# Edge coefficients made in the first attention pass and loaded by chunk, in a two-layer graph network

**Trace summary.** How to read it: one execution, slowest core, us unless ns; L and a number is a source line. 1 busy time by engine, 2 the same in 40 slices (tenths; PEclk the granted TensorE clock), 3 DMA queues, 4 the chain that set the end, 5 groups by cost and what they waited for, 6 DMA issues and landing times. The chain is left out here.

```text
span 6909.7 us, 131642 instructions
## 1 busy us (share of the span) xinstructions
PE 4529.4 (66%) x26486; PEld 3376.8 (49%) x26486; DVE 5897.9 (85%) x15548; ACT 3507.9 (51%) x11229; POOL 4766.9 (69%) x4814
## 2 busy tenths in 40 slices
PE   4666667677777666666677777742556666666668
PEld 3555555556666545555556665631323333333336
DVE  4677888889999867788888999987888899999996
ACT  5333334444444223333344444446667777778885
POOL 2577777777777257777777777724777777777772
PEclk7788999999999978998999999976999999999999
DMA  5433333333333343333333333323222222222222
GB/s 203 142 101 101 103 103 103 102 104 102 104 104 103 91 133 102 102 103 102 102 102 102 103 104 103 104 88 119 57 59 58 59 58 59 59 59 59 59 59 86
DMA packets 311498, 650.57 MB, mean 94 GB/s; under 512 B 94408, under 2 KB 169687, under 8 KB 309450
## 3 DMA queue, kind: packets, MB, share of 16 engines
q0 software_dynamic: 217104, 581.09, 29.7%
q1 hardware_dynamic: 82394, 48.94, 2.4%
q10 hardware_dynamic: 11232, 12.47, 0.7%
HBM read 571.58 MB, written 70.59 MB: 93 GB/s over the span
## 5 line engine op out<-in xcount | busy, mean ns | idle before, releaser
L823 POOL DMA_INDIRECT e_kv<-kv,e_idx x3126 | 3111.1, 995 | 967.1 <-issue 915.9
L1451 PE MATMUL m_agg<-m_vals,m_oh 128*128 128x352 f32 x3708 | 1272.8, 481 | 923.5 <-DVE m_vals L1507 923.3
L823 POOL DMA_INDIRECT m_hv<-h_planar,m_idx x1563 | 1527.4, 977 | 484.0 <-issue 463.2
L985 PE MATMUL e_agg<-e_vals,e_ohf 128*128 128x136 f32 x7488 | 1259.6, 308 | 458.5 <-DVE e_vals L1140 413.8
L1451 PEld LDWEIGHTS m_agg<-m_vals,m_oh 128*128 128x128 f32 x3708 | 666.7, 193 | 1529.3 <-issue 1260.8
L985 PEld LDWEIGHTS e_agg<-e_vals,e_ohf 128*128 128x128 f32 x7488 | 1032.2, 203 | 640.6 <-ACT e_vals L1052 409.3
L1063 ACT ACTIVATE e_qw<-e_q_ps 128x12 f32<-128x12 f32 x1248 | 240.0, 192 | 2123.0 <-DVE e_prod L1123 2112.0
L975 PE MATMUL e_q_ps<-qtab,e_ohT 128*128 x7488 | 1168.8, 297 | 26.9 <-ACT e_ohT L1038 26.5
L1123 DVE TENSOR_TENSOR e_prod<-e_kv,e_q_ps 128x384 f32<-128x384 f32 x1248 | 681.3, 546 | 464.7 <-SPq L794 401.2
L975 PEld LDWEIGHTS e_q_ps<-qtab,e_ohT 128*128 128x128 f32 x7488 | 1051.1, 209 | 41.4 <-issue 40.0
L964 PE MATMUL e_ohT_ps<-ident_b,e_oh 128*128 128x128 bf16 x3744 | 451.6, 233 | 807.0 <-DVE e_oh L1108 804.4
(11 more groups left out here) (180 smaller groups left out, 5486.1 us busy)
## 6 DMA issues: line engine op xcount, KB each, us to landing
e_kv<-kv,e_idx POOLq DMA_INDIRECT x3126
kv<-n_kvs POOLq DMA_DIRECT2D x28, 896.0 KB, 4.9
m_hv<-h_planar,m_idx POOLq DMA_INDIRECT x1563
n_xin<-x_p SPq DMA_DIRECT2D x28, 448.0 KB, 4.1
skip<-n_kvs POOLq DMA_DIRECT2D x28, 448.0 KB, 5.6
n_sin<-skip SPq DMA_DIRECT2D x28, 448.0 KB, 4.9
slot_coef<-o_co SPq DMA_DIRECT2D x5, 2496.0 KB, 7.8
m_co<-slot_coef ACTq DMA_DIRECT2D x78, 156.0 KB
```

The source lines that it names most:

```text
L823: pool.indirect_dma_start(out=ring[:, s, :], out_offset=None, in_=table, in_offset=bass.IndirectOffsetOnAxis(ap=idx[:, q * RING * C + s:q ...
L985: last = pe.matmul(agg[:, ch % 2, 0:OW], ohf[:, ch % 2, r, :], vals[:, ch % 2, r, :], start=(r == 0), stop=(r == C - 1))
L1451: last = pe.matmul(agg[:, ch % 2, 0:MW], oh[:, ch % 2, r, :], vals[:, ch % 2, r, :], start=(r == 0), stop=(r == C - 1))
```

**Starting point.**

| what | value |
|---|---|
| median of 3 runs | 6897.51 us |
| profiled execution | 6911.34 us, span 6909.7 us |
| mean granted TensorE clock | 0.925 |
| VectorE busy | 5897.9 us (85%), 15548 instructions |
| GpSimd busy | 4766.9 us (69%), 4814 instructions |
| TensorE busy | 4529.4 us (66%), 26486 matmuls |
| ScalarE busy | 3507.9 us (51%), 11229 instructions |
| gathers of the attention passes | 3126, 995 ns mean |
| gathers of the message pass | 1563, 977 ns mean |

**Task.**

```python
edge_index = jnp.stack([src, dst])
h = jnp.maximum(_layernorm(x, axis=-1), 0.0)
x = x + _L0_gnn_ref(h, edge_weight, ..., edge_index)      # two _transformer_conv layers
h = jnp.maximum(_layernorm(x, axis=-1), 0.0)
x = x + _L1_gnn_ref(h, edge_index, edge_attr_9, w0, w1, w2, w3, w4)
...
# _transformer_conv: softmax over the edges of each destination
kj = k[src] + e
vj = v[src] + e
alpha = jnp.einsum('ehc,ehc->eh', q[dst], kj) / sqrt(C)
...
out = segment_sum(vj * w, dst) + x @ Ws + bs
...
# _L1_gnn_ref: tensor product of x[src] with the attributes, summed by destination
for k, (i1, i2, io) in enumerate(_INSTR):
    seg = einsum('uvw,ijk,eui,evj->ewk', weights[k], _W3J[k], x1s, x2s) * _NORM[k]
    out = out.at[:, e:f].add(...)
out = segment_sum(summand, dst) / sqrt(10)
```

**Patch.** The attributes are laid out by chunk before the launch. The first attention pass loads those of 24 tiles (8 chunks) per group, makes their 13 coefficients with 13 ScalarE copies and 2 VectorE operations in the first 66 of 78 groups, and stores them by chunk. `step_tables` no longer gathers, transposes or multiplies attributes; ScalarE takes over its weight copy. The message pass keeps the coefficients of 16 chunks in SBUF, in the same slots as the gathered rows, and SyncE loads them by halves of the ring (66 transfers, not 78 on ScalarE's queue), asking 10 chunks ahead instead of 3 when it returns slots. VectorE reads them from SBUF at the slot's address, not from PSUM. The block number of a step is unpacked from the packed record, and the records of the message pass lie in a tensor of their own, stored and loaded again.

```diff
@@ step_tables
-                for buf, tab in ((rows_d, "dst_t"), (rows_w, "ew_t"), (rows_a, "attr_t")):
+                for buf, tab in ((rows_d, "dst_t"), (rows_w, "ew_t")):
...
                     pe.transpose(ps[r][:, 1, :], rows_dl[:, e], ident[:, :])
-                    pe.transpose(ps[r][:, 2, :], rows_w[:, q, e], ident[:, :])
-                    for a in range(9):
-                        dst = ps[r][:, 3, :] if a == 8 else pa[2 * (n % 2) + a // 4][:, a % 4, :]
-                        last = pe.transpose(dst, rows_a[:, q, a * R + r * P:a * R + (r + 1) * P], ident[:, :])
-                    last.then_inc(tr, 1)
+                    pe.transpose(pw[r][:, 0, :], rows_w[:, q, e], ident[:, :]).then_inc(tr, 1)
...
-                    for col, a, w in single:
-                        act.activation(o_co[:, k % 2, :, col], at(a), ACT.Copy, scale=w).then_inc(coz, 1)
+                act.activation(wr[:, here].rearrange("p (n r) -> p n r", r=C)[:, :, r], pw[r][:, 0, :], ACT.Copy).then_inc(ew, 1)
...
-                sp.dma_start(env["coef_d"][:, cols, :], o_co[:, q, :, :]).then_inc(st[q], 16)
+            sp.dma_start(env["mrec_d"], mrec[:, :]).then_inc(mst, 16)
+            sp.wait_ge(mst, 16)
@@ relay
-def relay(nc, sp, S, L, NT, idx, src_p, lastr, freed):
+def relay(nc, sp, S, L, NT, idx, src_p, lastr, freed, ahead=AHEAD, fetch=None, fetched=None):
...
+            if fetch and j % HALF == 0:
+                sp.wait_ge(fetched[j // HALF], 16 * (2 * m + q + 1))
             sp.nop(nofuse=True)
             sp.sem_inc(S["landed"], 1)
-            t = (2 * m + q) * RING + j + AHEAD
+            t = (2 * m + q) * RING + j + ahead
...
             freed(sp, end)
             sp.nop(nofuse=True)
             sp.sem_inc(S["free"], 1)
+            if fetch and (t % HALF == HALF - 1 or t == NT - 1):
+                fetch(sp, t // HALF)
@@ attention_pass, TensorE
-                b = nc.values_load(rec[0:1, 0, bass.ds(step(m, q, ch), 1)], ...)
-                col = b * QW
+                word = nc.values_load(rec[0:1, bass.ds(step(m, q, ch) + BACK, 1)], ...)
+                col = pe.compute_val((word >> 14).with_bounds(min_val=0, max_val=env["NBE"] - 1) * QW)
@@ attention_pass, ScalarE (first pass only)
+            def attributes(g):
+                if g < GC:
+                    act.dma_start(attr[:, g % 2, :, :], env["attr_p"][:, g, :, :]).then_inc(S["attr"][g % 2], 16)
+
+            def coefficients(g, ch):
+                if ch == 0:
+                    act.wait_ge(S["attr"][g % 2], 16 * (g // 2 + 1))
+                    if g >= 2:
+                        act.wait_ge(S["cst"][g % 2], 16 * (g // 2))
+                    for d, (_, _, (a, w)) in enumerate(double):
+                        act.activation(second[:, d, :], attr[:, g % 2, a, :], ACT.Copy, scale=w).then_inc(S["c2"], 1)
+                for col, a, w in single[2 * ch:2 * ch + 2]:
+                    act.activation(coef[:, g % 2, :, col], attr[:, g % 2, a, :], ACT.Copy, scale=w).then_inc(S["c1"], 1)
+                if ch == NCH - 1:
+                    act.wait_ge(S["c1"], len(single) * (g + 1))
+                    act.wait_ge(S["cd"], len(double) * (g + 1))
+                    act.nop(nofuse=True)
+                    act.dma_start(env["coef_d"][:, g * T:(g + 1) * T, :], coef[:, g % 2, :, :]).then_inc(S["cst"][g % 2], 16)
+                    attributes(g + 2)
@@ attention_pass, VectorE (first pass only)
+            def two_terms(g):
+                dve.wait_ge(S["c2"], len(double) * (g + 1))
+                for d, (col, (a, w), _) in enumerate(double):
+                    dve.scalar_tensor_tensor(out=coef[:, g % 2, :, col], in0=attr[:, g % 2, a, :], scalar=w, in1=second[:, d, :],
+                                             op0=ALU.mult, op1=ALU.add).then_inc(S["cd"], 1)
...
                     chain(ch, 5)
+                    if ch == LAG and g < GC:
+                        two_terms(g)
@@ message_pass
-        co = sb("co", [P, 2, T, NCOEF])
+        co = sb("co", [P, RING * C, NCOEF])
+        mrec = sb("mrec", [1, env["NBLK"] * P], I32)
...
-            relay(nc, sp, S, L, NT, idx, env["src_p"], lastr, freed)
+            def fetch(sp, half):
+                q, n = half % 2, min(HALF, NT - half * HALF) * C
+                sp.dma_start(co[:, q * HALF * C:q * HALF * C + n, :],
+                             env["coef_d"][:, half * HALF * C:half * HALF * C + n, :]).then_inc(cl[q], 16)
+
+            sp.dma_start(mrec[:, :], env["mrec_d"]).then_inc(ld, 16)
+            relay(nc, sp, S, L, NT, idx, env["src_p"], lastr, freed, HALF + 2, fetch, cl)
...
-                act.activation(co_ps[:, q, 0:T * NCOEF], co[:, q, :, :].rearrange("p t k -> p (t k)"),
-                               ACT.Copy).then_inc(cs, 1)
...
-                        act.activation(vals[:, ch % 2, r, 0:D], hv[:, bass.ds(first + r, 1), :], ACT.Copy, scale=co[:, q, s, 12:13])
+                        act.activation(vals[:, ch % 2, r, 0:D], hv[:, bass.ds(first + r, 1), :], ACT.Copy,
+                                       scale=co[:, bass.ds(first + r, 1), 12])
...
-                    by_coef = cp[:, q, s0:s0 + C, 0:12].rearrange("p r (k i) -> p r k i", i=3).unsqueeze(4)\
+                    by_coef = co[:, here, 0:12].rearrange("p r (k i) -> p r k i", i=3).unsqueeze(4)\
                         .to_broadcast((P, C, 4, 3, MUL))
```

More of the change, by code:

```diff
@@ L42 @@
 AHEAD = 3
+HALF = RING // 2
 REC = 3
@@ L76, in ring_groups, with coef_groups @@
     return ceil_div(nt, RING)
+def coef_groups(nt):
+    return ceil_div(nt * C, T)
 def slot_uses(nt, j):
@@ L129, in wigner_112, with build @@
     return r / np.linalg.norm(r)
-def build(nc, x_p, src_p, dst_t, dlast, ew_t, attr_t, weights, out):
+def build(nc, x_p, src_p, dst_t, dlast, ew_t, attr_p, weights, out):
     n_rows = x_p.shape[0]
@@ L137, in build @@
     SP = NBLK * P * C
-    assert NT + NBE <= MASK and n_rows == NBE * P and dst_t.shape[0] == NT + 1 and G >= 6 and NBE >= 4 and NT >= 6 * RING
+    assert NT + NBE <= MASK and n_rows == NBE * P and dst_t.shape[0] == NT + 1 and G >= max(6, coef_groups(NT) + 2) and NBE >= 4 and NT >= 6 * RING
     def scratch(name, shape, dt):
         return nc.dram_tensor(name, shape, dt, kind="Internal").ap()
-    coef_d = scratch("slot_coef", (P, SP, NCOEF), F32)
+    coef_d = scratch("chunk_coef", (P, coef_groups(NT) * T, NCOEF), F32)
     rec_d = scratch("step_records", (REC, NBLK, P), F32)
+    mrec_d = scratch("message_records", (1, NBLK * P), I32)
     kv_d = [scratch(f"kv{l}", (NBE * P, 2 * D), F32) for l in range(2)]
@@ L158, in build @@
         wr = top.enter_context(nc.sbuf_tensor("wr", [P, SP], F32))
-        rec = top.enter_context(nc.sbuf_tensor("rec", [1, REC, NBLK * P], I32))
+        rec = top.enter_context(nc.sbuf_tensor("rec", [1, NBLK * P], I32))
         lastr = top.enter_context(nc.sbuf_tensor("lastr", [1, NT], I32))
@@ L188, in step_tables @@
     dlr, wr, rec, lastr = env["dlr"], env["wr"], env["rec"], env["lastr"]
[L189 to L192, removed]
     R = C * P
@@ L221, in step_tables @@
         rows_w = sb("rows_w", [P, 2, R])
-        rows_a = sb("rows_a", [P, 2, 9 * R])
         rows_df = sb("rows_df", [P, R])
         rows_dl = sb("rows_dl", [P, R])
-        o_at = sb("o_at", [P, 9, P, C])
-        second = sb("second", [P, N_TWO, R])
-        o_co = sb("o_co", [P, 2, P * C, NCOEF])
+        mrec = sb("mrec", [1, NBLK * P], I32)
         ps = [c.enter_context(nc.psum_tensor(f"pt{i}", [P, 4, P], F32)) for i in range(3)]
-        pa = [c.enter_context(nc.psum_tensor(f"pa{i}", [P, 4, P], F32)) for i in range(4)]
+        pw = [c.enter_context(nc.psum_tensor(f"pw{i}", [P, 4, P], F32)) for i in range(3)]
         consts = sem("pre_consts"); consts0 = sem("pre_consts0"); dl_in = sem("pre_last"); cd = sem("pre_calc")
@@ L234, in step_tables @@
         rf = sem("pre_rowsf"); tr = sem("pre_tr"); ev = sem("pre_ev")
-        atc = sem("pre_attr"); coz = sem("pre_coef"); tw = sem("pre_two")
-        st = [sem(f"pre_store{q}") for q in range(2)]
+        mst = sem("pre_store"); ew = sem("pre_w")
         block = c.enter_context(nc.Block())
@@ L239, in step_tables @@
         B_READY = 18 + NBLK
[L242 to L246, removed]
         @block.gpsimd
@@ L276, in _ @@
                     .then_inc(bin_, 16)
[L277 to L280, removed]
-                sp.dma_start(env["coef_d"][:, cols, :], o_co[:, q, :, :]).then_inc(st[q], 16)
-            for q in range(2):
-                sp.wait_ge(st[q], 16 * ((NBLK + 1 - q) // 2))
+            sp.wait_ge(rp, 1)
+            sp.dma_start(env["mrec_d"], mrec[:, :]).then_inc(mst, 16)
+            sp.wait_ge(mst, 16)
         @block.tensor
@@ L297, in _ @@
                     if n >= C:
-                        pe.wait_ge(ev, 2 * (n - C + 1))
-                    if n >= 2:
-                        pe.wait_ge(atc, 3 * (n - 1))
+                        pe.wait_ge(ev, n - C + 1)
+                        pe.wait_ge(ew, n - C + 1)
```

(98 more changed lines are left out.)

**Effect.** The edit cost 2.3% of the run time.

| | before | after |
|---|---|---|
| median | 6897.76 us (4 runs) | 7059.6 us (4 runs, 7053.71 to 7070.82) |
| ratio to before, 95% interval | 1 | 1.0234 [1.0221, 1.0247] |
| span of the profiled execution | 6909.7 us | 7068.6 us |
| node stage begins (its GpSimd fill) | 100.00 us | 36.24 us |
| attention passes, start of first to start of last gather | 252.1 to 4540.3 us | 193.5 to 4478.7 us |

The kernel is slower by 2.3%. The span's 158.9 us come out of the stage times: the message pass begins 58.8 us earlier (4762.4 to 4703.6), its gathers take 231.7 us longer (2234.3 against 2002.6), and VectorE's last product follows the last gather 14.9 us sooner (6.2 against 21.1 us). -58.8 + 231.7 - 14.9 = 158.0 us; the other 0.9 us lie behind that product.

What follows compares the result with a forecast made beforehand. The prediction took GpSimd's gather issue rate to bound the passes. From 6897.5 us it took 57 us off for the first stage and added 10 us for the attention and message passes: 6850 us, range 6833 to 6884.

Steps and rivals of the forecast that it cites:

- What binds the passes: Attention and message passes: bound by the rate at which GpSimd issues gathers, 1.28 us each in both late stretches.
- The change leaves the number of gathers alone: Passes bound by GpSimd's gathers: their number stays as it was; no term in us was given for this.
- The first stage: Stage before the node stage: without attribute work, the next stage begins at about 43 us, 57 us earlier.
- The attention pass: First attention pass: added ScalarE copies hidden, two VectorE operations per group hidden except near the end; about 5 us.
- The message pass's new addresses and loads: Message pass: one more address per step on VectorE and ScalarE, felt only in the last steps; about 5 us.
- The coefficient loads: Message pass: half-ring loads of 160 KB should land in time, six landed chunks ahead of their use.
- The strongest way to the other side: Message-pass address work or chained load 60 us, attention-pass one-hot copies delayed 20 us: about 6920 us; slower 0.04.

**Why the prediction was wrong.**

The prediction was 6850 us, 48 us faster; the kernel took 7059.6 us, 162 us slower. The main cause: with the coefficients in SBUF and no longer in PSUM, VectorE's two coefficient products take both inputs from SBUF, and a GpSimd gather that starts while the larger one runs is held until 0.82 us after its end. The gathers last 1126 ns on average in place of 977. 1563 gathers at 149 ns more are 233 us, in a pass that goes at their rate. Reading the same coefficients from PSUM again, with all the rest of the change in place, gave 6866.32 us against 6902.34 for the kernel before beside it; moving only this operand to SBUF in the kernel before gave 7087.62 us.

- **What binds the passes: right.** It named the rate of the gathers, 1.28 us each in either late stretch. The slowdown came through just that rate: 136 gathers in the stretch from 6500 to 6700 us instead of 156.
- **"The change leaves the number of gathers alone": the step that failed.** The number stayed at 1563, but the sum took the length of one for fixed. The term missing, put at nothing without a reason, is 1563 x 149 ns = 233 us. The trace of before had the warning. Between 5200 and 6600 us, gathers that started in the large product, with one input in SBUF and one in PSUM, took 0.947 us, none of 351 over 1.0 us, while of 229 that started in VectorE's first add behind the products, which has both inputs in SBUF, 133 took longer than 1.0 us. The change turned 1.8 us of each step (products of 1.35 and 0.45 us) from the first kind into the second. Of these it was the large product that cost: 617 gathers started in it, one in nearly every step, and took 283 us over 0.945 us each; before, 334 started in one of the adds and took 49 us over.
- **The first stage: right, and 7 us too small.** Expected was a start of the next stage at about 43 us instead of 100 us; it was 36.2 us, 64 us earlier. The first block's data were taken up at 16.0 us (17 expected), the five blocks took 3.5 us each (4 expected), and 2.7 us were left for the rest (6 expected). The node stage behind took 5.1 us longer (157.2 us from its GpSimd fill to the first gather, 152.1 before), for which no cause was looked for, so that the message pass began 59 us earlier.
- **The attention pass: nearly nothing, where 5 us was expected.** The first pass, which has the added work, takes 2025.5 us from its first to its last gather, against 2029.3 before, and both passes with the stage between them 4285.2 us, against 4288.2. The added copies of 24 elements took 0.21 to 0.23 us each on ScalarE, the two VectorE operations 0.19 us each, and all of it fitted beside the gathers.
- **The message pass's new addresses and loads: small.** 5 us was expected. With everything of the change but the operand's place the gathers of the pass took 2013.0 us, 10.4 more than before, with one more ScalarE copy per step than the changed kernel has; how much of the 10.4 us is the copy's isn't separated. They lie in the lengths of the gathers, more of which started in an add (476, not 334). The small copy made VectorE wait 147.0 us in all, which the gathers covered. The coefficient loads landed in time, as expected: within 3.2 us in the changed kernel, and no wait of SyncE ended with one. By the code, though, a load is issued three chunks before the announcement that needs it, not six.
- **The strongest way to the other side: the sign right, the cause wrong.** It laid 60 us on address work or on the load inside the announcing chain, and 20 us on the attention pass, and slower had a chance of 0.04. With all those loads and addresses in place and the coefficients in PSUM, the kernel was faster than the one before.
- **What came back at the pass's end.** VectorE lagged behind the gathers at the end of the pass before (its last product began 21.1 us after the last gather, 6.2 us after the change), so 14.9 of the 232 us were not felt.

The Trainium skill, "SBUF — State Buffer", section "Who interferes with whom", says that a VectorE instruction with two SBUF inputs contends with a GpSimd instruction that reads SBUF, because its second input comes through a read interface that the two share, and that one with at most one SBUF input, outside the modes that use both ports, doesn't. These traces agree for the gather, whose index list lies in SBUF: 388 of 391 held in the product with two SBUF inputs, 0 of 351 in the same product with one (5200 to 6600 us). That the index read is what is held, no run here shows.

What stays open: the changed kernel's gathers took 1126 ns and those of the kernel before with only the operand moved 1102 ns, 37 us over the pass. They start earlier inside the product (0.75 against 0.83 us behind its start) and so wait longer for its end, but what sets that offset wasn't tried. Nor is it known why a gather held by the small product alone was often held through the add behind it too, while one held by the large product was not held through the small one.

**What to carry to other kernels.**

Where GpSimd's gathers set the rate, the place of VectorE's operands is part of the gather's cost: look in the timeline at the length of gathers by the VectorE operation that is running when they start, before an operand is moved from PSUM to SBUF; the long operation is the dear one, as a gather may wait for all that is left of it. A small ScalarE copy into PSUM can pay for itself: here one copy of 39 elements per partition a step, on an engine that had room, was worth 193 us. When an engine's rate bounds a pass, ask of a change not only whether it alters the number of that engine's instructions, but whether it alters what runs beside them.

**What the runs showed of the hardware.**

- A gather that starts while a VectorE operation with both inputs in SBUF is running doesn't take a fixed time more: it ends 0.82 us after that operation's end (0.80 to 0.83 us for 614 of the 615 long gathers of the changed kernel and for 311 of the 312 of the kernel before; the one left over is in each the first of the pass), however early it began, up to 2.1 us long. One that starts with 0.12 us or less of the operation left isn't long, and one without such company takes 0.94 to 0.95 us on average. The exception: with only the small product reading SBUF twice, 160 gathers that started in it were held until 0.82 us after the end of the first add behind it.
- The order decides. Between 5200 and 6600 us, 391 gathers of the changed kernel that started 0.07 us before the second add, both of whose inputs are in SBUF, took 0.94 us, and so did 184 of the kernel before that started up to 0.1 us before one of its adds (0.948 us).
- The hold is felt on one side only. The large product took 1355 ns on average with both inputs in SBUF against 1349 with one in PSUM, at most 1431, while the gathers rose by 149 ns on average. The Trainium skill, "SBUF — State Buffer", section "SBUF: two separate sides", has the pair as an exclusive lock in which whichever starts first keeps the other out. The traces agree where VectorE starts first. An operation kept out by a running gather isn't seen here: the second add of the changed kernel began 0.07 us after a gather and took its usual 0.55 us.
- The place of the operand made next to no difference to VectorE's own speed: the small product of 288 elements took 447 ns at the median before, and 451 ns with both inputs in SBUF.
